# Second large attention with 32-row score groups and denominators by TensorE, and the layers behind it batch by batch

### Which function is being tuned?

```python
x = x + tanh(g_xattn[1]) * L1_xattn(layernorm(x), ctx)      # 16 heads of 64
x = x + tanh(g_ffn[1])   * L1_ffn(layernorm(x))             # quantised, gelu
x = x + tanh(g_xattn[2]) * L2_xattn(layernorm(x), ctx, mask)
x = x + tanh(g_ffn[2])   * L2_ffn(layernorm(x))
x = x + tanh(g_xattn[3]) * L3_xattn(layernorm(x), ctx)      # one head, bias
x = x + tanh(g_ffn[3])   * L3_ffn(layernorm(x))             # one of 8 experts for each sequence

# L2_xattn: 16 heads of 8 numbers
scores = where(mask == 0, -1e9, einsum('bhqd,bhkd->bhqk', q, k)) / sqrt(8)
out = einsum('bhqk,bhkd->bhqd', softmax(scores), v)  ->  out @ Wo.T + bo
# L2_ffn: rows of activations rounded to 8 bits, weights to three values
bitlinear(x, w) = act_quant(x) @ weight_quant(w).T
out = bitlinear(silu(bitlinear(x, w_gate)) * bitlinear(x, w_up), w_down)
```

### What does the change do?

In L2x, two pairs of banks take the scores, four heads (one group of 32 rows of queries and keys) to a bank; keys stand in a group form of 4 x 77 columns. The exponentials are transposed as they are; a second set of 26 matmuls with a matrix of ones by heads gives the denominators, beside the values, and DVE divides after it, two tiles at a time. Batch 0 of L2x is projected and quantised within the attention. L2f takes tiles in pairs, and POOL rounds seven of eight tiles. L3x and L3f alternate the batches, and probabilities are divided after the matmul with the values. Idle matmuls are fewer. Shortened to its core:

```diff
-        k2blk = sb("k2blk", [P, B, H, R])
+        k2grp = sb("k2grp", [P, B, 4, R])
+        headones = sb("headones", [P, CH, D])
...
+        score_banks = ctx.enter_context(nc.psum_tensor("score_banks", [P, 4, 512], F32))
...
POOL
-            normalise("L2x", 0, 2)
             add_bias("L2x", bo2, 2)
-            normalise("L2x", 2, T)
...
+            for n in range(T):
+                if n != T - 2:
+                    pool.wait_ge(gscale_ready, n // 2 + 1)
+                    pool.tensor_scalar(guf[:, n % 4, :], guf[:, n % 4, :], tsc[:, 5, n:n + 1], MAGIC,
+                                       ALU.mult, ALU.add).then_inc(gq_ready, 1)
...
ACT
+                    for i, (h0, h1) in enumerate(PAIR_HEADS):
+                        act.wait_ge(pair_free[i], n + 1)
+                        part = pr4[n % 4][:, h0 * R:h1 * R]
+                        act.activation(part, part, ACT.Exp, scale=scale).then_inc(q_exp, 1)
...
PE
+                def scores(n, pair):
...
+                    for i in range(2):
+                        pe.matmul(two[:, i, 0:4 * R].rearrange("p (h r) -> p h r", h=4), identb[:, :],
+                                  penalty[:, n, :].unsqueeze(1).to_broadcast([P, 4, R]), start=True, stop=False)
+                    for i in range(2):
+                        rows = slice((2 * pair + i) * QD, (2 * pair + i + 1) * QD)
+                        ins = pe.matmul(two[:, i, 0:4 * R], q2T[rows, n // TB, n % TB * P:(n % TB + 1) * P],
+                                        k2grp[rows, n // TB, :, :].rearrange("p h r -> p (h r)"),
+                                        start=False, stop=True)
...
+                def weighted(n):
...
+                    by_groups(bank[:, t * P:(t + 1) * P], v2[:, n // TB, :, :], n)
+                    by_groups(bank[:, (2 + t) * P:(3 + t) * P], headones,
+                              n).then_inc(O.full(key) if t else pT_used, 1)
...
+                for n in range(T):
+                    pe.wait_ge(q_exp, 2 * n + 1)
+                    transpose_chunks(("pT", "L2x", n, 0), pr4[n % 4], *TCH[0], ident)
+                    if n + 2 < T:
...
+                        scores(n + 2, 0)
+                    pe.wait_ge(q_exp, 2 * n + 2)
+                    transpose_chunks(("pT", "L2x", n, 1), pr4[n % 4], *TCH[1], ident)
+                    if n >= 1:
+                        weighted(n - 1)
+                    if n + 2 < T:
+                        scores(n + 2, 1)
+                    transpose_chunks(("pT", "L2x", n, 2), pr4[n % 4], *TCH[2], ident)
...
+                    if n == TB + 2:
+                        project(0)
...
             for b in range(B):
                 key_bias(b)
-            idle_work(acquire(TR, ("lnT", "L3x", 0)), 6)
+            idle_work(acquire(TR, ("lnT", "L3x", 0)), 4)
             transpose_rows("L3x", 0)
-            idle_work(acquire(TR, ("lnT", "L3x", 1)), 2)
+            idle_work(acquire(TR, ("aT3", 0)), 2)
             scores_3(0)
-            idle_work(acquire(TR, ("lnT", "L3x", 1)), 6)
+            idle_work(acquire(TR, ("aT3", 0)), 4)
+            probabilities_3(0)
             transpose_rows("L3x", 1)
-            idle_work(acquire(TR, ("aT3", 0)), 2)
+            attention_out_3(0)
             scores_3(1)
-            idle_work(acquire(TR, ("aT3", 0)), 4)
...
+            probabilities_3(1)
+            attention_out_3(1)
...
-            idle_work(acquire(TR, ("lnT", "L3f", 0)), 12)
+            idle_work(acquire(TR, ("lnT", "L3f", 0)), 8)
...
+            down_3(0)
             for c in range(C):
                 up_3(1, c)
-            for b in range(B):
-                down_3(b)
+            down_3(1)
...
DVE
+                def divide(half):
...
+                    step(dve.reciprocal(shares[:, :], bank[:, 2 * P:4 * P]))
+                    dve.tensor_tensor(o2T[:, b, first:first + 2 * P], bank[:, 0:2 * P], shares[:, :],
+                                      ALU.mult).then_inc(O.free(key), 1)
...
+                for n in range(T):
+                    for pair in range(2):
+                        less_max(n, pair)
+                    if n == 0:
+                        statistics("L2x", 1)
+                    if n == 1:
+                        less_mean("L2x", 1)
+                    if n >= TB and n % 2 == 0:
+                        divide(n // 2 - 2)
+                divide(2)
+                updated_by_l2x(0)
+                quantise_l2f(0)
+                divide(3)
...
+            updated_by_l2x(1)
+            gated_pair(0)
+            quantise_l2f(1)
+            gated_pair(2)
+            gated_pair(4)
+            gated_pair(6)
+            updated_by_l2f(0)
             less_mean("L3x", 0)
-            normalise("L3x", 1)
...
+            updated_by_l2f(1)
+            softmax_in(("s3", 0), 0)
+            less_mean("L3x", 1)
+            sums_3(0)
+            softmax_in(("s3", 1), 1)
+            updated_by_l3x(0)
+            sums_3(1)
```

More of the change, by code:

```diff
@@ L129, in bank_keys @@
         for n in range(T):
-            if layer == "L2x" and n < B:
-                s.append(("q2", n))
-            s += [(layer, n, i) for i in range(len(HEADS))]
+            if layer == "L1x":
+                s += [(layer, n, i) for i in range(len(HEADS))]
+        if layer == "L2x":
+            t[-B:] = [("lnT", layer, 0), ("q2", 0)]
         for n in range(T):
             t += [("pT", layer, n, i) for i in range(len(TCH))]
-            if n % TB == 0:
+            if layer == "L1x" and n % TB == 0:
                 o.append((layer, n // TB))
-            if n % TB == TB - 1 and layer == "L2x":
-                o.append(("o2", n // TB))
+            if layer == "L2x" and n == 0:
+                t += [("lnT", layer, 1), ("q2", 1)]
+            if layer == "L2x" and n % 2 == 0:
+                o.append((layer, n // 2))
+            if layer == "L2x" and n % TB == 2 and n > TB:
+                t.append(("o2", n // TB - 1))
+        if layer == "L2x":
+            t.append(("o2", B - 1))
         if layer == "L1x":
@@ L328, in flat @@
             return w[:, :, :].rearrange("p c k -> p (c k)")
[L331 removed]
+        score_banks = ctx.enter_context(nc.psum_tensor("score_banks", [P, 4, 512], F32))
+        banks = [score_banks[:, i, :] for i in range(4)]
+        banks += [ctx.enter_context(nc.psum_tensor(f"bank{i}", [P, 512], F32)) for i in range(4, 8)]
         s_keys, t_keys, o_keys = bank_keys()
@@ L556, in add_bias, with normalise @@
                                        ALU.add).then_inc(biased, 1)
-            def normalise(layer, first=0, last=T):
-                for n in range(first, last):
-                    pool.wait_ge(p_recip, T * (layer == "L2x") + n + 1)
+            def normalise():
+                for n in range(T):
+                    pool.wait_ge(p_recip, n + 1)
                     v = pr4[n % 4].rearrange("p (h r) -> p h r", h=H)
@@ L749, in attention @@
                         copy_chunks(("pT", layer, n, i), prT[:, n % 2, :, :], c0, c1)
[L750 to L753, removed]
+                    if layer == "L2x" and n == 0:
+                        prepare(1)
             transposed("L1x", 1)
@@ new lines, in _ @@
+            quantised("L2f", 0)
+            for n in range(TB):
+                gate_silu(n)
+            rounded_columns(0)
+            rounded_columns(1)
+            quantised("L2f", 1)
+            gate_silu(4)
+            gate_silu(5)
+            rounded_columns(2)
+            rounded_columns(3)
+            gate_silu(6)
+            gate_silu(7)
+            load_table(6, ACT.Exp)
+            rounded_columns(4)
+            rounded_columns(5)
+            act.wait_ge(gscale_ready, T // 2)
@@ L801, in _ @@
+            m = T - 2
+            act.activation(guf[:, m % 4, :], guf[:, m % 4, :], ACT.Identity, bias=magic[:, :],
+                           scale=tsc[:, 5, m:m + 1]).then_inc(last_rounded, 1)
+            rounded_columns(6)
+            rounded_columns(7)
             for b in range(B):
                 transposed("L3x", b)
-            for b in range(B):
                 act.wait_ge(*S.freed(("s3", b)))
                 act.activation(att[:, b, :, :], att[:, b, :, :], ACT.Exp, scale=D ** -0.5).then_inc(att_exp, 1)
-            for b in range(B):
@@ L820, in _ @@
             summed(0)
-            act.wait_ge(pick_ready, 1)
             relu(0, 0)
+            relu(0, 1)
             summed(1)
-            for c in range(1, C):
-                relu(0, c)
-            act.wait_ge(pick_ready, B)
+            relu(0, 2)
+            relu(0, 3)
             for c in range(C):
@@ L1116, in _, with attention_1 @@
             transpose_rows("L1x", 0)
-            def attention(layer):
+            def attention_1():
                 def scores(n):
                     for i, (h0, h1) in enumerate(HEADS):
-                        key = (layer, n, i)
+                        key = ("L1x", n, i)
                         bank = acquire(S, key)
```

(176 more changed lines are left out.)

239 lines of the change are left out of this document (113 added, 126 removed).

### What does the profiler show before the change?

The page is one execution under the profiler, slowest core; times in us unless marked ns, Lnnn a source line. Parts: engine busy times, 40 slices in busy tenths (PEclk is TensorE's granted clock), DMA queues, the critical chain, the costliest instruction groups (busy, mean ns, idle before and its releaser), DMA issues.

```text
span 346.8 us, 5264 instructions
## 1 busy us (share of the span) xinstructions
PE 281.1 (81%) x1880; PEld 204.2 (59%) x1880; DVE 216.8 (63%) x615; ACT 139.4 (40%) x263; POOL 110.0 (32%) x109
## 2 busy tenths in 40 slices
PE   4989465999999987569999669877998728597786
PEld 1659464899899673248788226334666415455346
DVE  3758598511121154999983768669998788755722
ACT  1121342554423353255562092125557439702160
POOL 5401107577764503135442100125545110110200
PEclk9998876799999996999999896999899967769999
DMA  7930406979775140760000100000000000000002
GB/s 194 362 124 9 113 2 209 336 214 324 245 223 162 38 121 0 249 236 2 0 2 2 60 0 2 0 0 0 3 2 0 2 0 0 3 0 0 0 3 61
DMA packets 17911, 28.63 MB, mean 83 GB/s; under 512 B 3632, under 2 KB 10494, under 8 KB 17886
## 3 DMA queue, kind: packets, MB, share of 16 engines
q1 hardware_dynamic: 15972, 25.12, 21.8%
q0 software_dynamic: 1536, 3.02, 3.7%
q10 hardware_dynamic: 378, 0.16, 0.3%
HBM read 25.21 MB, written 3.08 MB: 82 GB/s over the span
## 4 chain that ended last, share of the span: by engine, by line
PE 53%; DVE 25%; ACT 8%; issue 5%; POOL 5%; DMA 2%; ACTq 0%; DVEq 0%; POOLq 0%
PE bank L1076 7%; PE bank L1084 6%; PE bank L891 5%; PE bank L1143 5%; PE bank L871 4%; DVE psums L1637 3%; DVE pmax L1631 3%; PE bank L1126 2%; DVE pr L1632 2%; PE bank L1128 2%; PE bank L1323 2%; PE bank L1334 2%; PE bank L1044 2%; POOL pr L562 2%; DVE ln L1378 2%
## 5 line engine op out<-in xcount | busy, mean ns | idle before, releaser
L541 POOL TENSOR_TENSOR rstd<-var,minus_half 128x4 f32<-128x4 f32 x16 | 16.4, 1027 | 120.7 <-DVE var L1373 120.5
L562 POOL TENSOR_TENSOR pr<-pr,psums 128x1232 f32<-128x1232 f32 x12 | 27.0, 2249 | 45.5 <-DVE psums L1639 45.5
L891 PE MATMUL bank<-onesb,identb 128*128 128x512 bf16 x103 | 31.2, 448 | 0.3 <-ACT hT L768 0.3
L1612 DVE COPY acc<-bank 128x128 f32<-128x128 f32 x23 | 6.7, 292 | 38.8 <-PE bank L1084 38.8
L572 POOL DMA_INDIRECT pr<-lnd,source x23 | 24.0, 1045 | 21.4 <-DVE source L1568 14.7
L613 ACT ACTIVATE prT<-bank 128x512 f32<-128x512 f32 (+1 forms) x48 | 21.9, 485 | 21.3 <-PE bank L871 21.1
L1631 DVE TENSOR_REDUCE pmax<-bank 128x6 f32<-128x462 f32 (+1 forms) x48 | 26.9, 561 | 3.8 <-PE bank L1130 3.7
L871 PE MATMUL bank<-ident,pr 128*128 128x128 f32 (+1 forms) x140 | 21.0, 277 | 8.0 <-POOL pr L562 6.2
L585 POOL DMA_INDIRECT yt<-acc,back x23 | 22.6, 981 | 15.1 <-DVE acc L1612 10.8
L1378 DVE TENSOR_SCALAR ln<-x,mv,rstd 128x128 f32<-128x128 f32 x64 | 18.9, 358 | 13.3 <-POOL rstd L541 13.2
L1076 PE MATMUL bank<-prT,experts 128*128 128x128 f32 x184 | 26.1, 288 | 0.5 <-issue 0.5
(11 more groups left out here) (313 smaller groups left out, 569.8 us busy)
## 6 DMA issues: line engine op xcount, KB each, us to landing
experts<-in_w SPq DMA_DIRECT2D x23, 512.0 KB, 4.9
experts<-in_w SPq DMA_DIRECT2D x2, 2048.0 KB
lnd<-ln SPq DMA_DIRECT2D x4, 256.0 KB, 2.6
experts<-yt SPq DMA_DIRECT2D x4, 256.0 KB, 3.6
x<-in_x SPq DMA_DIRECT2D x2, 256.0 KB, 4.1
wkv<-in_wk SPq DMA_DIRECT2D x1, 512.0 KB, 7.1
wkv<-in_wv SPq DMA_DIRECT2D x1, 512.0 KB, 6.4
wqT<-in_wqT SPq DMA_DIRECT2D x1, 512.0 KB, 7.0
```

The costliest lines, as they stand in the source:

```text
L562: pool.tensor_tensor(v, v, psums[:, n % 4, 1, :].unsqueeze(2).to_broadcast([P, H, R]), ALU.mult).then_inc(p_ready, 1)
L891: pe.matmul(bank[:, :].rearrange("p (c k) -> p c k", c=C), identb[:, :], onesb[:, :].unsqueeze(1).to_broadcast([P, C, P]), start=True, sto ...
```

### How long did it take before?

| | |
|---|---|
| time, median of 3 runs | 360.03 us (354.11 to 360.15) |
| profiled execution, its own time | 348.53 us |
| span of the profiled execution | 346.8 us |
| mean granted clock of TensorE | 0.911 of full speed |
| busy of the span | PE 281.1 us (81%), DVE 216.8 us (63%), ACT 139.4 us (40%), POOL 110.0 us (32%) |

### What happened to the run time?

Change in run time: +4.4%.

The changed kernel takes 369.87 us (median of 10 runs, 365.19 to 375.98), the kernel before 354.36 us (median of 10 runs, 350.36 to 360.15). The ratio is 1.044, with a 95% interval of 1.037 to 1.051: slower by some 15.5 us. A median here is over all runs, while a ratio compares only the fast runs of each kernel, those within 1.5% of its fastest, so that the two need not agree.

What follows compares the result with a forecast made beforehand. The prediction took TensorE to become the bound of the second attention, in place of VectorE. Gains of 2 + 3 + 5 + 1 = 11 us, taken from 360.03 us, gave 349 us, range 339 to 358.

Steps and rivals of the forecast that it cites:

- The first transposes start 13 us earlier: Second attention: without GpSimd's normalisation ahead of them, transposes can start near 227 us, not 240.53 us, 13 us earlier.
- TensorE becomes the bound, at 5.1 to 6.2 us a tile, so the attention ends 2 us earlier: Second attention: a second block of 26 matmuls fills TensorE, 41 to 49 us for eight tiles; about 2 us gained.
- The way to the slow side: Second attention: serial row groups and denominators exceed 6.2 us a tile at a lower clock, 364 us; chance of slower 0.05.
- VectorE falls to 3.6 us a tile: Second attention: VectorE's work falls from some 5 us to an estimated 3.6 us a tile, division included.
- 3 us at the entry and within L2f: Behind the second attention: earlier quantising of batch 0, pairing and GpSimd's rounding, less batch 1's quantising, gain 3 us net.
- 5 us in L3x: Third attention: six idle matmuls and two multiplications fewer, with batch 0 running ahead, gain 5 us.
- 1 us in L3f: Last layer, 24 us of TensorE's own matmuls: down of batch 0 before up of batch 1 saves 1 us.

### Why was the prediction wrong?

Predicted was 349 us, a gain of 11 on the 360.03 us then on record; measured were 369.87 against 354.36 us, a loss of 15.5. **The main cause is a ring of queues in the second attention**, over TensorE, VectorE and ScalarE. In the changed kernel ScalarE copies a tile's third chunk group only after both exponentials of two tiles on; those wait for VectorE, which waits for scores that TensorE issues after a weighted sum; and TensorE's transposes wait for the copy. The period was 6.5 us a tile. With the copy moved ahead of the exponentials (and a table load of 1.28 us with them) and nothing else, the period was 5.35 us, first scores to last weighted sum 56.7 us and not 66.4, and the kernel took 359.7 us and not 369.9, as a ratio to the kernel before 1.026 and not 1.044. ScalarE's queue had the same order in the kernel before, where it did no harm: there TensorE issued the scores up to three tiles ahead, and its transposes waited for such a copy for 1.0 us in all. The change cut that lead to two tiles, with half of the scores behind a weighted sum, and left ScalarE's order as it was. That the longer lead alone would have kept the ring away was not tried.

The Trainium skill ("Perfetto Trace Analysis", section "Optimization Strategy") says that the same gap repeating on the engine that should be full can mean too few buffers for the next tile. The trace has such a gap, 1.1 us before the transposes of each tile, waiting for a copy to free a bank; but here it went with no buffer added, by the order alone.

Point by point:

- *The first transposes start 13 us earlier.* Right in kind. They came 6.2 us after the first scores, where it was 18.1 us before, so 11.9 us earlier. But batch 1's normalisation, transposes and queries now stand between the first tiles, and in every trace of the changed attention TensorE's granted clock fell to its lower level there (0.50 from 244 to 254 us; the queries matmul of a batch took 2.05 us there, where it takes 1.11; the kernel before had a shorter dip, 0.60 from 242 to 246 us). The first weighted sum came 21.4 us after the first scores (before 23.7), so only 2.3 us of the early start were left at that point. The prediction had put this filling of the pipeline at nothing.
- *TensorE becomes the bound, at 5.1 to 6.2 us a tile, so the attention ends 2 us earlier.* **This is the step that failed.** The amount was right: 5.35 us a tile once the ring was gone. But it was summed engine by engine, and the order in which ScalarE's queue meets the others was never followed, so the period was set at an engine's work when a ring made it 6.5 us. And even 5.35 us is no gain: in the kernel before, VectorE set the pace at 4.9 us a tile (maxima of successive tiles at 249.24, 254.16 and 259.08 us). It runs ahead through GpSimd's late start, and seven weighted sums follow in 26.4 us (246.1 to 272.5 us), 3.8 us each. First scores to last weighted sum was 50.9 us before, 66.4 us after, 56.7 us with the order mended. The term of minus 2 us was in fact plus 15.5 in these traces.
- *The way to the slow side* was given 0.05: row groups one after another and over 6.2 us a tile. The period did exceed that, by another mechanism, and the lower granted clock came (a mean of 0.858 and not 0.911 in the traces). The row groups do overlap: two 32-row score matmuls of 308 columns take 0.72 to 0.74 us together in the chain, where each full one of that width took 0.52 us before. The 0.599 us that the prediction reads for 462 columns is one of two records of a matmul; both take 1.0 us. With the mask, the scores of a tile came to 2.1 us in the run with the order mended, within its 1.5 to 2.6. The Trainium skill ("TensorE: Matmul & The Clock Gate", Part 3, "Measured speedup vs the span model") gives 3.07 times for four tiles of 32 rows and 512 columns; the two of 308 columns here reach 1.4 times.
- *VectorE falls to 3.6 us a tile.* Mis-sized: maxima and subtractions are 3.2 us, but the division is not 0.4 but 1.1 us a tile, since a reciprocal of 256 columns took 1.75 us. In the changed kernel it lay off the path but for 2.2 us after each batch's last sum; with the order mended it stood on it once more, for 2.1 us ahead of the last tile's maxima, and it set the pace once the ring and the denominators were gone.
- *Building the ones was not in the sum at all.* GpSimd's fill and two selects lie over VectorE's four normalising instructions of L0f, which took 3.89 us where they take 1.11 without them: 2.8 us, right on the path. The Trainium skill ("GPSIMD Engine Reference", "Specifications") says that GpSimd shares its SBUF interfaces with VectorE and contends with VectorE instructions in a two-port mode or with two SBUF inputs. The trace agrees that the two contend, with GpSimd's instructions as long either way; whether these VectorE instructions meet one of the two conditions isn't shown.
- *3 us at the entry and within L2f, 5 us in L3x, 1 us in L3f.* With the old attention and the new layers the kernel took 350.62 us, ratio 0.995 (0.985 to 1.005): at most a small gain. In that trace the entry to L2f is 5.0 us shorter. From the first product to the first update of L2f it is 17.4 us and not 15.7, since batch 1's quantisation moved in. From there to the last output of L3x it is 17.9 us and not 21.3, with ten idle matmuls fewer (the prediction counts six); but the clock differed too, 0.50 from 300 to 310 us in the trace of before and 0.87 in this one, so how much of the 3.4 us is the change's stays open. The downs of L3f in turn cost 1.8 us by exposing two waits of 0.88 us for a relu. Together minus 5, plus 1.7, minus 3.4 and plus 1.8 make a gain of 4.9 us at the most, not 9; first scores to the end of the span is 119.3 us there, and was 124.4.

The account then stands at plus 15.5 (attention), plus 2.8 (ones) and minus 3 (entry to L2f), 15.3 us, beside 15.5 measured. That it comes so close is partly luck: each stretch is read from one trace, and the stretch ahead of L2x, of which only the ones are counted, differs by 7.7 us between the same two traces. Of the attention's 15.5 us, 9.7 went with the order of ScalarE's queue. Left with the order mended and the ones built later is a ratio of 1.019 (1.011 to 1.028). Leaving out the denominator matmuls as well took 3.8 us more off first scores to last weighted sum, of which 1.9 us came back behind it. The other 2 us of the attention, and how much of them is the low clock at the attention's start, were not tried apart.

### What carries over to other kernels?

Before an engine's work is summed to a period, write down the order of each queue for one tile and follow one buffer round all engines; an instruction that reaches two tiles ahead may stand before one that frees a buffer of this tile only where what it waits for was issued well before. A change that shortens one engine's lead calls for another look at the orders that relied on it. A pipeline that starts late but with a backlog can end first, so an early start is worth only what the queues behind it can keep. Work taken off the busiest engine is not free where it lands: a division of 16 columns became one of 256, and a matrix of constants built on GpSimd held up VectorE in a layer far ahead of the change.

### What did the runs show of the hardware?

- A reciprocal of 128 x 256 float32 out of PSUM took 1.75 us, 6.8 ns a column, in all traces of the changed attention; the multiplication of the same 256 columns took 0.43 us, and a reciprocal of 16 columns 0.25 us.
- Four VectorE instructions on 128 x 128 float32 in SBUF took 3.89 us in place of 1.11 us while GpSimd ran a fill and a select of 1,280 columns; GpSimd's instructions (1.16, 2.48 and 2.51 us) took no longer than alone (1.17, 2.48 and 2.46 us). VectorE's last of the four ended 0.26 us behind the end of GpSimd's first select (at 46.17 and 45.91 us).
- The granted clock of TensorE moves the kernel by several us from run to run. Two of the experiments' kernels have the same code up to a step of L0f (the scan over the blocks) and reached it at 51.7 and 45.8 us; from 20 to 30 us the granted clock was 0.53 in the one and 1.00 in the other.
